# Row-maximum products of two heads on separate halves of the partitions, 64 rows each

### What is the reference?

```python
# x (4,1024,128); Wq, Wk, Wv (16,64,128); proj (1024,128); all float32
xn = (x - mean) / sqrt(var + 1e-5)
q, k, v = (einsum('bse,hde->bhsd', xn, W) + b for each of the three)
scores = einsum('bhsd,bhtd->bhst', q, k) / 8, above the diagonal -inf
att = softmax(scores) / 8
s = (att @ v, heads side by side) @ proj
w = int4-rounded kernel;  g = silu(xn @ w + bias + (xn @ a) @ b)
out = x + s * g
```

### Which lines change?

- Rounded q and k of head 0 are written to rows 0 to 63 of QA and KA, those of head 1 to rows 64 to 127 (before: both heads to rows 0 to 63). The remainder of k and the copy of q go to the other 64 rows. The bias tile has 128 rows so that it stands on the same partitions.
- A maximum product contracts 64 rows only, rounded q against rounded k: head 0 on rows 0 to 63, head 1 on rows 64 to 127. The two heads alternate, so that product n and n + 1 are of different heads. It waits for the rounded parts alone, no more for the remainders or the copy of q. Those waits move to the first score of a unit.
- The copies of q and of k by DMA are two DMAs each, one per head, with the same bytes in all.
- VectorE's maxima alternate between the heads in the same way; their number and shapes stay.
- All order tables have new numbers. Those of TensorE's maxima and of SyncE are shown; the others (AT for all kinds and engines, V_AT, ONCE) are replaced as well and left out here.

```diff
 AT = {
     "pe": {
...
-        "max": (-10.23, -10.02, -9.49, -9.14, -7.6, -6.45, -6.45, -5.48, -5.48, -4.16, -3.85, -3.6, -3.28, -2.73,
-            -1.84, -1.84, -1.74, -1.1, -0.69, -0.23, 0.2, 0.87, 2.86, 3.01),
-        "maxT": (-2.52, 4.83),
-        "qk": (-20.49, -14.36, -13.87, -10.61),
...
+        "max": (-13.49, -12.84, -12.83, -11.41, -11.4, -10.85, -10.51, -10.51, -9.36, -9.3, -8.24, -8.24, -7.88,
+            -7.88, -7.21, -7.21, -6.99, -6.24, -4.84, -4, -4, -3.94, -2.92, -0.79),
+        "maxT": (-1.14, 0.38),
+        "qk": (-20.5, -20.5, -16.43, -10.56),
...
     "sp": {
-        "qk": (-16.52, -16.52, -15.58, -10.75),
-        "neg_max": (2.64, 3.07),
-        "out": (30.18,),
+        "qk": (-48.49, -30.43, -30.24, -29.1),
+        "neg_max": (-20.02, -13.8),
+        "out": (28.99,),
     },
...
@@ -207,7 +207,7 @@
         wT_lo = sb("wT_lo", [P, HP, 2, P], F32R)
         wvT_hi = sb("wvT_hi", [P, HP * P], F32R)
         wvT_lo = sb("wvT_lo", [P, HP * P], F32R)
-        b_all = sb("b_all", [D, 2, H])
+        b_all = sb("b_all", [P, 2, H])
         bv_col = sb("bv_col", [P, H])
         pj = sb("pj", [P, HP * E])
 
@@ -300,8 +300,8 @@
         masked_ready = sem("masked_ready", 2 * len(MASKED))
         p_lo_ready = sem("p_lo_ready", 2 * NPC)
 
-        qA_filled = sem("qA_filled", 1, weight=16)
-        kB_filled = sem("kB_filled", 1, weight=16)
+        qA_filled = sem("qA_filled", 2, weight=16)
+        kB_filled = sem("kB_filled", 2, weight=16)
         max_row = [sem(f"max_row{h}", 1, weight=16) for h in range(2)]
         out_written = [sem(f"out_written{par}", 1, weight=16) for par in range(2)]
 
@@ -358,8 +358,10 @@
 
             load_pair(0)
             load_pair(1)
-            sp.dma_start(b_all[:, 0, :], b_cols[0], allow_slow_non_contiguous=True).then_inc(s["consts_loaded"], 16)
-            sp.dma_start(b_all[:, 1, :], b_cols[1], allow_slow_non_contiguous=True).then_inc(s["consts_loaded"], 16)
+            for c in range(2):
+                for i in range(2):
+                    sp.dma_start(b_all[c * D:(c + 1) * D, i, :], b_cols[i], allow_slow_non_contiguous=True
+                                 ).then_inc(s["consts_loaded"], 16)
             for c in range(2):
                 sp.dma_start(bv_col[c * D:(c + 1) * D, :], bv_cols, allow_slow_non_contiguous=True).then_inc(s["consts_loaded"], 16)
             sp.dma_start(wv_all[:, :, :], w_rows[2].rearrange("(c p) e -> p c e", p=P)).then_inc(s["wv_loaded"], 16)
@@ -373,11 +375,15 @@
                 if (kind, n) == ("qk", 1):
 
                     wait(sp, hi_ready, u, 4)
-                    inc(sp.dma_start(QA[D:P, par, :, :].bitcast(F32), QA[0:D, par, :, :].bitcast(F32)), qA_filled)
+                    for h in range(2):
+                        own, other = slice(h * D, (h + 1) * D), slice((1 - h) * D, (2 - h) * D)
+                        inc(sp.dma_start(QA[other, par, h, :].bitcast(F32), QA[own, par, h, :].bitcast(F32)), qA_filled)
                 elif (kind, n) == ("qk", 3):
 
                     wait(sp, hi_ready, u, 8)
-                    inc(sp.dma_start(KB[0:D, par, :, :].bitcast(F32), KA[0:D, par, :, :].bitcast(F32)), kB_filled)
+                    for h in range(2):
+                        own = slice(h * D, (h + 1) * D)
+                        inc(sp.dma_start(KB[0:D, par, h, :].bitcast(F32), KA[own, par, h, :].bitcast(F32)), kB_filled)
                 elif kind == "neg_max":
 
                     wait(sp, neg_max_ready, u, n + 1)
@@ -444,7 +450,7 @@
 
         @block.scalar
         def _(act):
-            act.wait_ge(s["consts_loaded"], 64)
+            act.wait_ge(s["consts_loaded"], 96)
 
             def item(kind, u, n):
                 turn, par = (kind, u, n), u % 2
@@ -478,10 +484,11 @@
                     which, half = n // 2, n % 2
                     wait(act, turn_ready[kind], u, n + 1)
                     for h in range(2):
-                        dst = (QA, KA)[which][0:D, par, h, half * HALF:(half + 1) * HALF]
-                        head = u % HP * 2 + h
-                        inc(nc.scalar.activation(dst, turn_bank(turn)[h * D:(h + 1) * D, :], ACT.Identity,
-                                                 bias=b_all[:, which, head:head + 1]), hi_ready)
+
+                        rows, head = slice(h * D, (h + 1) * D), u % HP * 2 + h
+                        dst = (QA, KA)[which][rows, par, h, half * HALF:(half + 1) * HALF]
+                        inc(nc.scalar.activation(dst, turn_bank(turn)[rows, :], ACT.Identity,
+                                                 bias=b_all[rows, which, head:head + 1]), hi_ready)
                 elif kind == "zT_copy":
 
                     wait(act, turn_ready["zT"], u, n + 1)
@@ -557,12 +564,12 @@
 
             def row_max(u, n):
 
-                h, (i, _, keys, diagonal) = n // NMX, MAXES[n % NMX]
+                h, (i, _, keys, diagonal) = n % 2, MAXES[n // 2]
                 col = i if diagonal else T + i - 4
                 if u == 0 and n == 0:
                     dve.wait_ge(s["causal_ready"], 1)
                 ps = turn_bank(("max", u, n))[:, 0:keys]
-                if n % NMX == 0:
+                if n < 2:
 
                     wait(dve, turn_ready["maxT"], u, h + 1 - 2)
                 wait(dve, maxes_ready, u, n + 1)
@@ -574,7 +581,7 @@
                 else:
                     ins = nc.vector.reduce_max(mx[:, h, col:col + 1], ps, AX.X)
                 inc(ins, maxes_used)
-                if n % NMX == NMX - 1:
+                if n >= 2 * NMX - 2:
 
                     wait(dve, maxes_used, u, n + 1)
                     inc(nc.vector.tensor_tensor(out=mx[:, h, 4:8], in0=mx[:, h, 4:8], in1=mx[:, h, 8:12], op=ALU.max),
@@ -637,10 +644,11 @@
 
                     wait(dve, hi_ready, u, 2 * (n + 1))
                     for h in range(2):
-                        hi = (QA, KA)[which][0:D, par, h, cols]
-                        lo = (QB[0:D, par, h, cols], KA[D:P, par, h, cols])[which]
-                        ins = nc.vector.scalar_tensor_tensor(out=lo, in0=turn_bank(("qk", u, n))[h * D:(h + 1) * D, :],
-                                                             scalar=b_all[:, which, u % HP * 2 + h:u % HP * 2 + h + 1],
+                        rows = slice(h * D, (h + 1) * D)
+                        hi = (QA, KA)[which][rows, par, h, cols]
+                        lo = (QB[0:D, par, h, cols], KA[(1 - h) * D:(2 - h) * D, par, h, cols])[which]
+                        ins = nc.vector.scalar_tensor_tensor(out=lo, in0=turn_bank(("qk", u, n))[rows, :],
+                                                             scalar=b_all[rows, which, u % HP * 2 + h:u % HP * 2 + h + 1],
                                                              in1=hi.bitcast(F32),
                                                              op0=ALU.add, op1=ALU.subtract)
                     inc(ins, lo_ready)
@@ -729,7 +737,7 @@
                         inc(nc.vector.scalar_tensor_tensor(out=gate_sb[:, par, :], in0=gate_sb[:, par, :], scalar=v_unscale[:, 0:1],
                                                            in1=g_den[:, :], op0=ALU.mult, op1=ALU.mult), gate_set)
 
-            dve.wait_ge(s["consts_loaded"], 64)
+            dve.wait_ge(s["consts_loaded"], 96)
             run("dve", item)
 
 
@@ -752,7 +760,9 @@
 
                         wait(pe, max_row[h], u, 1)
                         if h == 0:
-                            wait(pe, kB_filled, u, 1)
+                            wait(pe, lo_ready, u, 4)
+                            wait(pe, qA_filled, u, 2)
+                            wait(pe, kB_filled, u, 2)
                         if u == 0 and h == 0:
                             pe.wait_ge(s["fixed_ready"], 6)
 
@@ -805,13 +815,12 @@
                         wait(pe, name, before, at)
                     ps = turn_bank(turn)
                     if kind == "max":
-                        h, (i, key0, keys, _) = n // NMX, MAXES[n % NMX]
-                        if n in (0, 4):
-
-                            wait(pe, lo_ready, u, 4 if n else 3)
-                        if n == 0:
-                            wait(pe, qA_filled, u, 1)
-                        inc(mm(ps[:, 0:keys], QA[:, par, h, i * P:(i + 1) * P], KA[:, par, h, key0:key0 + keys],
+
+                        h, (i, key0, keys, _) = n % 2, MAXES[n // 2]
+                        rows = slice(h * D, (h + 1) * D)
+                        if n in (0, 8):
+                            wait(pe, hi_ready, u, 8 if n else 6)
+                        inc(mm(ps[:, 0:keys], QA[rows, par, h, i * P:(i + 1) * P], KA[rows, par, h, key0:key0 + keys],
                                start=True, stop=True), maxes_ready)
                         return
                     if kind == "qk":

```

More of the change, by code:

```diff
@@ L65 @@
-        "maxT": (-2.52, 4.83),
-        "qk": (-20.49, -14.36, -13.87, -10.61),
-        "zT": (18.6, 23.77),
-        "proj": (27.91,),
-        "gate": (17.22,),
```

(53 more changed lines are left out.)

### What does the profiler show before the change?

The page is one execution under the profiler, slowest core; times in us unless marked ns, Lnnn a source line. Parts: engine busy times, 40 slices in busy tenths (PEclk is TensorE's granted clock), DMA queues, the critical chain, the costliest instruction groups (busy, mean ns, idle before and its releaser), DMA issues.

```text
span 1072.4 us, 31505 instructions
## 1 busy us (share of the span) xinstructions
PE 988.4 (92%) x11553; PEld 818.0 (76%) x11553; DVE 945.3 (88%) x2378; ACT 911.3 (85%) x1811; POOL 798.1 (74%) x1042
## 2 busy tenths in 40 slices
PE   3799998999999999999999999999999999999997
PEld 2478886877787877887777778787778787777776
DVE  5888998889899999899989899989989998988882
ACT  2579997888889888999888899988898988889885
POOL 1168887677778777788777788877777877777886
PEclk9899998999999999999999999999999999999997
DMA  4122220222111222111222212122211122221110
GB/s 104 40 46 48 44 41 14 44 43 44 35 30 44 44 44 43 31 35 24 44 44 63 44 22 44 24 44 44 44 35 31 25 43 44 44 43 32 34 24 6
DMA packets 24073, 42.29 MB, mean 39 GB/s; under 512 B 6752, under 2 KB 19824, under 8 KB 19824
## 3 DMA queue, kind: packets, MB, share of 16 engines
q1 hardware_dynamic: 23920, 40.28, 18.0%
HBM read 4.36 MB, written 2.10 MB: 6 GB/s over the span
## 4 chain that ended last, share of the span: by engine, by line
PE 61%; DVE 27%; issue 6%; POOL 3%; DMA 1%; SPq 1%; ACT 1%; POOLq 0%; DVEq 0%; ACTq 0%
PE bank L795 13%; PE bank L814 11%; PE bank L764 9%; PE bank L765 8%; DVE bank L571 7%; PE bank L849 5%; DVE mx L575 5%; PE bank L742 4%; DVE QB L642 4%; DVE mx L580 4%; PE bank L743 3%; PE bank L744 3%; POOL p_lo L425 2%; PE bank L843 2%; DVE KA L642 2%
## 5 line engine op out<-in xcount | busy, mean ns | idle before, releaser
L425 POOL TENSOR_TENSOR p_lo<-probs,p_hi 128x512 f16<-128x512 f32 (+1 forms) x640 | 671.3, 1072 | 12.4 <-ACT p_hi L467 1.7
L456 ACT ACTIVATE probs<-bank 128x512 f32<-128x512 f32 (+1 forms) x640 | 337.3, 553 | 52.9 <-PE bank L765 43.4
L467 ACT ACTIVATE p_hi<-probs 128x512 f16<-128x512 f32 (+1 forms) x640 | 350.8, 585 | 7.0 <-PE bank L795 5.7
L439 POOL TENSOR_SCALAR_AFFINE_SELECT probs<-probs 128x128 f32<-128x128 f32 (+1 forms) x384 | 127.9, 334 | 240.9 <-ACT probs L456 235.8
L795 PEld LDWEIGHTS bank<-V,p_hi 128*128 128x128 f16 x5120 | 251.7, 99 | 62.9 <-issue 41.0
L795 PE MATMUL bank<-V,p_hi 128*128 128x65 f16 (+1 forms) x5120 | 289.5, 195 | 2.1 <-POOL p_lo L425 2.1
L764 PE MATMUL bank<-QA,KA 128*128 128x512 f32 (+3 forms) x768 | 285.9, 381 | 1.2 <-ACT probs L456 0.6
L795 PE MATMUL bank<-V,p_lo 128*128 128x65 f16 x2560 | 274.1, 194 | 0.0
L571 DVE CUSTOM_DVE_ANT_0 bank<-bank,causal 128x128 f32<-128x128 f32 (+3 forms) x512 | 248.0, 498 | 25.1 <-PE bank L814 22.2
L765 PE MATMUL bank<-QB,KB 65*128 65x512 f32 (+3 forms) x768 | 265.1, 349 | 0.0
L814 PE MATMUL bank<-KA,QA 128*128 128x512 f32 (+3 forms) x768 | 232.0, 362 | 21.1 <-issue 6.8
(11 more groups left out here) (102 smaller groups left out, 1121.4 us busy)
## 6 DMA issues: line engine op xcount, KB each, us to landing
QA<-QA SPq DMA_DIRECT2D x32, 512.0 KB, 4.2
KB<-KA SPq DMA_DIRECT2D x32, 512.0 KB, 4.6
x_sb<-in_L_attn_x_dram SPq DMA_DIRECT2D x4, 512.0 KB, 6.3
out_dram<-out_sb SPq DMA_DIRECT2D x32, 64.0 KB, 4.4
QB<-neg_max SPq DMA_DIRECT2D x64, 4.0 KB
w_nat<-in_L_attn_Wq_dram SPq DMA_DIRECT2D x8, 64.0 KB, 2.6
w_nat<-in_L_attn_Wk_dram SPq DMA_DIRECT2D x8, 64.0 KB, 3.1
wv_all<-in_L_attn_Wv_dram SPq DMA_DIRECT2D x1, 512.0 KB, 5.5
```

The source lines that it names most:

```text
L425: inc(pool.tensor_tensor(out=p_lo[:, n % PART_SLOTS, P:P + cols], in0=probs[:, n % SLOTS, 0:cols], in1=p_hi[:, n % PART_SLOTS, P:P + cols] ...
L439: inc(pool.affine_select(out=diag, in_=diag, compare_op=ALU.is_ge, fill=0.0, base=0, pattern=[[0, len(segments)], [1, P]], channel_multipl ...
L456: inc(nc.scalar.activation(probs[:, n % SLOTS, 0:cols], score_ps[n % 2][:, 0:cols], ACT.Exp, scale=1.0 / SCALE), probs_ready)
L467: inc(nc.scalar.activation(p_hi[:, n % PART_SLOTS, P:P + cols], probs[:, n % SLOTS, 0:cols], ACT.Copy), p_hi_ready)
```

### How long did it take before?

| what | value |
| --- | --- |
| median of 3 runs | 1074.2 us (1071.93 to 1074.37) |
| profiled execution: time, span on the core | 1074.12 us, 1072.4 us |
| PE (TensorE products) busy | 988.4 us, 92% |
| PEld (weight loads) busy | 818.0 us, 76% |
| DVE (VectorE) busy | 945.3 us, 88% |
| ACT (ScalarE) busy | 911.3 us, 85% |
| POOL (GpSimd) busy | 798.1 us, 74% |
| granted TensorE clock, mean | 0.983 of full |

### What happened to the run time?

Run time went up by 6.4%.

The kernel after takes 1142.8 us (median of 4 runs, 1141.31 to 1143.85) against 1074.28 us (4 runs of the kernel before on the same chip). The ratio is 1.0642, 95% interval 1.0623 to 1.0661: 6.4% slower, outside the predicted range.

What follows compares the result with a forecast made beforehand. The prediction took TensorE as the fullest engine, with VectorE and ScalarE close behind. Side-by-side products save some 70 us there, a third to a half reaching the end, 25 to 30 us: likeliest 1047 us, between 1020 and 1090.

Steps and rivals of the forecast that it cites:

- TensorE is the fullest engine where the change acts: Where the change acts: TensorE works 472 of 500 us, VectorE 456 and ScalarE 444, so relief pays only until those fill up.
- Fewer rows alone save nothing: Maximum products: a 65-row product of 512 columns takes the same 0.40 us and 0.23 to 0.24 us pitch as a 128-row one.
- Two heads' products run side by side: Maximum products on TensorE: the gain has to come from two heads' products running at once on their own halves.
- If neighbours overlap fully, half goes, some 70 us: Maximum products on TensorE: 24 a unit cost about 4.3 us, 138 us over 32 units; full overlap saves some 70 us.
- a few alone: TensorE's order tables: not all maximum products are neighbours, as the tables leave a few without a partner; no size given.
- The rival: TensorE's 64/128-row changes: some 20 a unit lose 0.16 us each, 3.2 us against 2.2 saved; near 1106 us; chance about one in four.
- VectorE has about 90 idle us in the whole span: VectorE: 44 idle us in 500, about 90 in the span, 22 of them waits for the maximum products.
- Fewer waits shorten the fill, worth little in steady state: Waits for the remainder and the copy of q: having fewer shortens the fill, worth little in steady state; no size given.

### Why the kernel became slower, and the prediction was wrong

The prediction was 1047 us: two heads' products of 64 rows side by side would save some 70 us of TensorE's work, of which 25 to 30 us would reach the end. The kernel takes 1142.8 us against 1074.28.

**The main cause: at each change between 64-row products and their neighbours of 65 or 128 rows TensorE does not load weights ahead.** In the kernel before, with nothing else changed, 64-row maximum products took 1181.66 us and 65-row ones 1077.08 us. With the new tables, early waits and moved heads all kept (and the other head's rows at zero, the copy of q left out), 128-row products took 1044.14 us and 64-row ones 1143.91 us. The same edit costs 105 us on the one set of tables and 100 on the other. In the traces the first 64-row weight load of a group starts together with its product, and so does the load of the product behind the group; with 65 rows the load runs 0.23 us ahead. Between two 64-row products in a row on the same rows the second load does run ahead (in 98% of the groups that have a second), and a group of one, two or three loses about the same (0.29, 0.32, 0.28 us): it is the change that costs, not the narrow product. At an edge next to 512-column products the way into a group costs 0.32 to 0.33 us instead of 0.23 to 0.24, the way out of a lone product 0.42 instead of 0.23, and the next product's distance is about 0.10 us longer as well. The Trainium skill, TensorEngine Tiling (Array Packing), section Key Properties, says that changing the tiling mode drains the engine while a change of tile does not. The traces agree: the changes of mode cost what was just said, and a change of tile costs nothing, as the second product of a pair mostly starts 3 ns after the first.

**The sum as measured.** The kernel after has 472 groups of neighbouring maximum products, 15 a unit. In the kernel before with 64 rows, where nothing can overlap, a group costs 0.27 us on average against 65 rows, 130 us over its 476 groups; TensorE's work is 133 us more (1127.1 less 993.7), and 139 more than in the kernel before (988.4). Side-by-side running takes 27 us off that (1127.1 to 1100.1), which leaves 112 us more. The two kernels with zero rows, in the order of the kernel after, show the balance directly: a lone product loses 0.30 us on average and a group of two still 0.14 us, with what it saves already counted; over all groups that is 103 us, and TensorE's work differs by 105 (1099.0 less 993.8). TensorE's idle time fell from 84.0 to 42.0 us of the span, so 70 of the 112 us show in it (1072.4 to 1142.1 us). But 32 of these 42 us are not the edges' doing: with 128 rows on the new tables the idle time is 51.8 us already, with 64 rows 42.7. The times say the same: 30.6 us gained with 128 rows on the new tables (1074.76 to 1044.14), 99.8 lost by the 64 rows, 69 us in all, and the kernel after is 68.5 us slower.

Point by point:

- "TensorE is the fullest engine where the change acts": right. It worked 472 of 500 us before and 497 after.
- "Fewer rows alone save nothing": right as far as it went. A 65-row product costs what a 128-row one costs. But I took the 65-row product next door as the pattern for 64 rows, and 65 to 64 rows is the step that costs 105 us (1077.08 to 1181.66 us).
- "Two heads' products run side by side": right as a mechanism. Two of 512 columns took 0.50 us together, one took 0.49, and the next product followed after 0.43 and 0.42 us.
- "If neighbours overlap fully, half goes, some 70 us": the size was wrong. Of 472 groups 221 hold a single product, where "a few alone" were expected, so nearly a third of the 768 products had no partner, and the overlap gave 27 us (from the comparison of the two kernels' TensorE work).
- **The step that failed** was to count the edges as a rival with one chance in four instead of as a term of the sum. The rival said 20 changes a unit at 0.16 us, 3.2 us against 2.2 saved, 1106 us. The kernel has 30 changes a unit, at 0.27 us for the way in and out together 4.0 us, and saves 0.8 (27 us over 32 units). The price of a change was nearly right (0.14 us on average); the number of changes was half as large again, and the saving a third of what I took. Taken into the sum with these sizes, no saving was left to forecast. The number of changes could have been counted: the kernel before already runs its maximum products in 476 groups.
- "VectorE has about 90 idle us in the whole span": misread, the page gives 127 (1072.4 less 945.3). It decided nothing, as TensorE stayed the bound.
- "Fewer waits shorten the fill, worth little in steady state": not settled, perhaps too low. With 128 rows, the new tables and the early waits, but without the copy of q and the use of the remainder of k, the kernel took 1044.14 us, 2.8% under the kernel before (ratio 0.9722, 0.9699 to 0.9744). So the rest of the change, with that part left out, is worth 31 us. How much of that is the early waits, the tables or the part left out was not separated.

The granted clock is not the cause. In the profiled executions its mean fell from 0.983 to 0.970 of the span, but the four executions of the kernel after had 0.970, 0.982, 0.983 and 0.974 and took 1143.85, 1143.01, 1141.31 and 1142.59 us: with the clock of the kernel before it was still 67 us slower, and the lower clock goes with 2.5 us at most. From 500 to 1000 us the kernel after has 0.99 of the full clock and still gets through fewer products than before (5350 against 5683).

What the tables alone could mend stays open. When no maximum product stood alone any more (345 groups instead of 472), TensorE worked 31 us less, and the time stayed at 1142.74 us, since it waited as much longer, mostly for VectorE to read the maxima. Tables made anew for such an order were not tried.

### What carries over to other kernels?

Two 64-row products on separate halves of the partitions do run at once, but every stretch of them among 128-row products costs an entry and an exit (here 0.1 and 0.19 us with 512 columns, and about 0.1 us on the product behind unless that is narrow), while a partner of 512 columns saves 0.23 us. By these numbers, an estimate, one pair loses 0.16 us and two pairs in a row would gain 0.07. No run shows such a gain: in the kernel where no product stood alone, the products of the second pair started 0.16 us apart (median of the 31 groups of two pairs, of 384 and 512 columns). Count the stretches in the order that the engine runs, not the products. A contraction of 65 rows stays with its 128-row neighbours; where 64 rows stand alone among them, zero rows up to 128 are cheaper than the narrow product (1044 us against 1144).

### What did the runs show of the hardware that was not expected?

- One row decides: 64 rows 1181.66 us, 65 rows 1077.08 us, the rest of the program alike.
- The price goes by the group. With both heads on the same rows, a stretch with one, two or three 64-row products takes 0.29, 0.32 and 0.28 us longer than with 65 rows: within the group the weights are loaded ahead again.
- The way out of a lone 64-row product of 512 columns costs more than the way in (0.19 against 0.1 us). At both the load starts together with its own product; why the way out is dearer is not shown. It is less for narrow products: 0.11 us with 128 columns (0.25 against 0.14 us to the next product, 65 rows being the other).
- Two 64-row products side by side begin within 10 ns of each other, mostly 3 ns, in 182 of the 216 groups of two; most of the others are pairs of 512 columns that begin 0.05 to 0.1 us apart, for a reason that was not looked for. The Trainium skill, TensorE: Matmul & The Clock Gate, section Measured speedup vs the span model, gives about 4 ns for each further tile. The 3 ns and the pair's common 0.50 us agree. What the kernel feels is the 0.43 us from the pair to the 128-row product behind it, near the 0.46 us of two 128-row products one behind the other.
